# Deformable attention: steps of keys and values, clipped weights, and a new order of the loop

## The edit

The projection is applied to differences of neighbouring context columns instead of the columns (`STEP`), so that a clipped ramp, min(max(position - key, 0), 1), takes the place of the hat weight. VectorE makes such a tile in one pass from PSUM (23 tiles of 40); ScalarE makes the other 17 in two passes (relu(1 - relu(1 - x))). The bias of keys and values enters by a matmul of three bf16 rows (`BROW`), which GpSimd builds. Differences are made by VectorE for batches 0 and 1, by GpSimd for 2 and 3. GpSimd takes the split of three groups of positions instead of two, and two of the four weighted products. The loop runs in turns of 10 steps (all four batches and four heads), the samples of a turn in the next one. The last softmax is done in two halves.

```diff
+TURN = 2 * NK
+TWICE = ((1, 6), (0, 2, 4, 6, 8), (0, 2, 4, 6, 8), (0, 2, 4, 6, 8))
+BY_SCALAR = tuple(t % TURN in TWICE[t // TURN] for t in range(STEPS))
...
             power(LN_A)
+            bias_rows()
+            pool.wait_ge(loads["win"], 16)
+            steps(3)
+            steps(2)
+            pool.wait_ge(a_y, 2)
+            split(1)
             pool.wait_ge(a_y, 4)
             split(2)
             split(3)
...
+            for w in (1, 2):
+                pool.wait_ge(a_soft, 4 * w + 4)
+                for a in range(2):
+                    pool.tensor_tensor(VS[:, a, w], VS[:, a, w], over(SCO[:, a, w], HD, 2), ALU.mult).then_inc(a_mix, 1)
...
-                    def hat(v):
-
-                        act.wait_ge(a_abs, NK * v + RELU + 1)
-                        w = WT[:, v % 2, :, :, RELU, :]
-                        act.activation(w, w, ACT.Relu, scale=-1.0, bias=ones[:, 0:1]).then_inc(a_hat, 1)
+                    def rest_of(t):
+
+                        act.wait_ge(a_ix_ps, t + 1)
+                        if t >= 2 * TURN and not any(BY_SCALAR[t // TURN * TURN:t]):
+                            act.wait_ge(a_samp_ps, 4 * (t // TURN - 1))
+                        w, x = tile_of(t)
+                        act.activation(w, x, ACT.Relu, scale=-1.0, bias=ones[:, 0:1]).then_inc(a_rest, 1)
+
+                    def clipped(t):
+
+                        act.wait_ge(a_rest, by_scalar(t + 1))
+                        w = tile_of(t)[0]
+                        act.activation(w, w, ACT.Relu, scale=-1.0, bias=ones[:, 0:1]).then_inc(a_both, 1)
...
+            dve.wait_ge(loads["win"], 16)
+            dve.tensor_copy(STEP[:, :, :, :, 0].rearrange("p b j f -> p b f j"),
+                            WIN[:, :, 0:P].rearrange("p b (f j r) -> p b f j r", f=2, j=2)[:, :, :, :, 0]).then_inc(a_step, 1)
+            for b in range(2):
+                dve.tensor_tensor(STEP[:, b, :, :, 1:64], over_windows(WIN[:, b, :], 1), over_windows(WIN[:, b, :], 0),
+                                  ALU.subtract).then_inc(a_step, 1)
...
-                    dve.wait_ge(kvw_ps, 1)
-                    dve.wait_ge(loads["early_rows"], 16)
-                    for f in range(2):
-                        half = slice(64 * f, 64 * f + 64)
-                        ins = dve.tensor_tensor(KVW[half, 0:2, :, f, :], bank(WBANKS[0])[half].rearrange("p (j h n) -> p j h n", j=2, h=H),
-                                                over(row("bkv")[half].rearrange("p (h n) -> p h n", h=H), 2), ALU.add)
-                    ins.then_inc(kvw_first, 1)
                     positions(0)
                     dve.wait_ge(a_y, 1)
                     split(0)
...
+                    def clipped(t):
+
+                        dve.wait_ge(a_ix_ps, t + 1)
+                        if t >= 2 * TURN and all(BY_SCALAR[t // TURN * TURN:t]):
+                            dve.wait_ge(a_samp_ps, 4 * (t // TURN - 1))
+                        w, x = tile_of(t)
+                        dve.tensor_scalar(w, x, 0.0, 1.0, ALU.max, ALU.min).then_inc(a_w, 1)
...
-                    for step in range(2, 5):
-                        soften(2, step)
-                    taken(7, 0)
-                    taken(7, 1)
-                    soften(2, 5)
-                    soften(3, 0)
-                    soften(3, 1)
+                    soften(3, 0, 0)
+                    soften(3, 1, 0)
                     soften(2, 6)
                     for step in range(2, 7):
-                        soften(3, step)
+                        soften(3, step, 0)
+                    for step in range(7):
+                        soften(3, step, 1)
...
-                    def kv_windows(b):
-
+                    def kv_windows(b, some=range(2)):
+
+                        if b < 2:
+                            pe.wait_ge(a_step, 2 + b)
+                        else:
+                            pe.wait_ge(a_rp, 5 - b)
                         dst = bank(WBANKS[b])
-                        if b:
-                            pe.matmul(dst.rearrange("p (j n) -> p j n", j=2), ones[0:1, :],
-                                      bias_row[:, ROWS["bkv"]].unsqueeze(1).to_broadcast([1, 2, 2 * D]), start=True, stop=False)
-                        for j in range(2):
-                            ins = pe.matmul(dst[:, 2 * D * j:2 * D * j + 2 * D], WIN[:, b, QL * j:QL * j + P],
-                                            wkv, start=(b == 0), stop=(b == 0 or j == 1))
-                        ins.then_inc(kvw_ps, 1)
+                        for j in some:
+                            pe.matmul(dst[:, 2 * D * j:2 * D * j + 2 * D], STEP[:, b, j].rearrange("p f r -> p (f r)"),
+                                      wkv, start=(j == 0), stop=False)
+
+                    def kv_bias(b):
+
+                        pe.wait_ge(a_rp, 1)
+                        dst = bank(WBANKS[b])
+                        pe.matmul(dst.rearrange("p (j n) -> p j n", j=2), edge[:, 0:P],
+                                  BROW[:, :].unsqueeze(1).to_broadcast([3, 2, 2 * D]), start=False, stop=False)
+                        pe.matmul(dst[:, 0:2 * D], edge[:, P:2 * P], BROW[:, :], start=False, stop=True).then_inc(kvw_ps, 1)
...
-                    stay_warm(2, 4)
+                    kv_windows(0, (1,))
...
+                    kv_bias(0)
                     kv_windows(1)
+                    kv_bias(1)
+                    pe.wait_ge(a_y, 1)
+                    kv_windows(3)
+                    kv_bias(3)
                     pe.wait_ge(a_sel, 1)
                     for u in range(STEPS):
-                        v, k = u // NK, u % NK
+                        G, s_ = u // TURN, u % TURN
                         spread(u)
-                        if v >= 2 and k == 0:
-                            back(v - 2)
-                        if u == 0:
-                            pe.wait_ge(a_y, 1)
-                            kv_windows(3)
                         if u == 1:
                             pe.wait_ge(a_y, 4)
                             kv_windows(2)
-                        if u == 2:
+                            kv_bias(2)
+                        if u == 5:
                             queries()
-                        if v >= 1 and k in (1, 2):
-                            sample(v - 1, k - 1)
+                        if G >= 1:
+                            if s_ in (1, 3, 5, 7):
+                                sample(G - 1, s_ // 2)
+                            if s_ == 6:
+                                back(2 * G - 2)
+                        if G >= 2 and s_ == 0:
+                            back(2 * G - 3)
+                        if G == 3 and s_ == 8:
+                            sample(3, 0)
+                    back(5)
+                    sample(3, 1)
+                    sample(3, 2)
                     back(6)
-                    sample(7, 0)
-                    sample(7, 1)
-                    pe.wait_ge(a_abs, STEPS)
+                    sample(3, 3)
+                    tiles_read(STEPS)
                     stay_warm(2, 3)
                     back(7)
```

More of the change, by code:

```diff
@@ L86, in constants @@
     loc = np.where(rr[:, None] < 60, 64 * hf[:, None] + jq, odd)
-    mid = np.where(rr[:, None] < 60, 64 * hf[:, None] + jq // QL * QL + 14.96, odd)
+    mid = np.where(rr[:, None] < 60, 64 * hf[:, None] + jq // QL * QL + 15.5, odd)
+    first = np.tile((m % 64 == 0).astype(np.float32), (3, 1))
+    gap = np.tile((m == LEAD).astype(np.float32) - (m == LEAD - 1), (3, 1))
+    c["c_edge"] = bf16_bits(np.concatenate([first, gap], 1).astype(np.float32))
     c["c_place"] = np.concatenate([ref, fit, loc, mid, pick], 1).astype(np.float32)
@@ L276, in program @@
         WTF = sb("WTF", [P, 20480])[:, :]
-        WT = room(WTF, 5120)([P, 2, 4 * 4 * NK * QL]).rearrange("p a (h u k q) -> p a h u k q", h=4, u=4, k=NK)
+        WT = room(WTF, 10240)([P, 2, 4 * 8 * NK * QL]).rearrange("p a (h u k q) -> p a h u k q", h=4, u=8, k=NK)
         KEEP = sb("KEEP", [P, 5120])
-        first = room(WTF[:, 8192:20480], 12288)
+        first = room(WTF[:, 10240:20480], 10240)
+        TAIL = first([P, B, P])
         WIN = first([P, B, 160])
-        TAIL = first([P, B, P])
+        STEP = first([P, B, 2, 2, 64])
+        bias3 = first([P, 258])[0:3]
+        BREM, BTMP = first([P, 256])[0:3], first([P, 256])[0:3]
+        edge, BHI, BMD, BROW = (first([P, 128])[0:3].bitcast(BF16) for _ in range(4))
         DEV = first([P, 4, 256])
@@ L526, in halves_of, with over_windows @@
             return [BK[:, bk, 256 * h:256 * h + 256].rearrange("p (b n) -> p b n", b=2) for h, bk in enumerate((bk0, bk1))]
+        def over_windows(v, o):
+            ap = v[:, 0:P].rearrange("p (f j r) -> p j f r", f=2, j=2)
+            step = [list(d) for d in ap.ap]
+            step[-1][1] = 63
+            return bass.AP(tensor=ap.tensor, offset=ap.offset + o, ap=step)
         down_halves = [BK[:, 2:4, 0:P], BK[:, 4:7:2, 0:P]]
```

(119 more changed lines are left out.)

208 lines of the change are left out of this document (105 added, 103 removed).

## The program it belongs to

```python
K = jnp.einsum('bmd,ed->bme', k, Wk) + bk
V = jnp.einsum('bmd,ed->bme', v, Wv) + bv
Qp = jnp.einsum('bqd,ed->bqe', q, Wq) + bq
off = jnp.einsum('bqd,ed->bqe', Qp, Woff) + boff
...
loc_x = jnp.mod(ref + off + loc, sign_lens[:, None, None, None])
xg = loc_x / (key_len - 1) * 2.0 - 1.0
ix = ((xg + 1.0) * key_len - 1.0) / 2.0
x0 = jnp.floor(ix)
dx = ix - x0
...
sk = 0.5 * (w0 * _gather_pad0(Kh, i0) + w1 * _gather_pad0(Kh, i1))
sv = 0.5 * (w0 * _gather_pad0(Vh, i0) + w1 * _gather_pad0(Vh, i1))
scores = jnp.einsum('bhqd,bhqkd->bhqk', Qh / math.sqrt(HD), sk)
attn = jax.nn.softmax(scores, axis=-1)
ctx = jnp.einsum('bhqk,bhqkd->bhqd', attn, sv)
ctx = ctx.transpose(0, 2, 1, 3).reshape(Bq, Q, H * HD)
return jnp.einsum('bqd,ed->bqe', ctx, Wo) + bo
```

## Baseline

| what | value |
|---|---|
| time, median of 3 | 281.7 us (280.32 to 284.13) |
| the profiled execution | 281.98 us, span 280.2 us |
| first stage | from 0 to about 75 us of the span |
| TensorE busy, whole span | 254.9 us (91%) |
| VectorE / ScalarE / GpSimd busy, whole span | 179.3 / 124.8 / 60.3 us |
| granted TensorE clock, 20 to 30 us | 0.50 |
| granted TensorE clock, 35 to 50 us | 1.00 |
| first positions ready (L1136 ends) | 15.1 us |
| first sample (L1935) | 29.7 us |

### Its profile

One profiled execution on the slowest core, in us unless ns is written; L12 is line 12 of the kernel. 1 busy time (PEld: TensorE's weight loads), 2 busy tenths in 40 slices (PEclk: granted clock), 3 DMA queues, 4 the chain that ended last, 5 costly groups with the idle time before them and its releaser, 6 DMA issues.

```text
span 280.2 us, 5190 instructions
## 1 busy us (share of the span) xinstructions
PE 254.9 (91%) x2032; PEld 187.6 (67%) x2032; DVE 179.3 (64%) x488; ACT 124.8 (45%) x268; POOL 60.3 (22%) x80
## 2 busy tenths in 40 slices
PE   8998898788988988989999999887999889999995
PEld 8645666566755567434469556457787779999995
DVE  5880577686556844989985556879677954652111
ACT  1154787672345112433320694768326174233331
POOL 5069900000020005817621000140134001000000
PEclk9965699899799999799999999999999999999999
DMA  7962000000497040000000000000000000000000
GB/s 213 340 215 91 0 2 5 2 0 5 158 430 311 2 151 2 0 2 0 1 0 0 5 2 2 0 2 0 2 1 0 2 1 0 2 0 21 0 0 20
DMA packets 5678, 13.96 MB, mean 50 GB/s; under 512 B 2194, under 2 KB 3730, under 8 KB 5011
## 3 DMA queue, kind: packets, MB, share of 16 engines
q1 hardware_dynamic: 4208, 10.73, 10.5%
q10 hardware_dynamic: 1442, 2.87, 3.1%
HBM read 13.34 MB, written 0.26 MB: 49 GB/s over the span
## 4 chain that ended last, share of the span: by engine, by line
PE 62%; DVE 25%; ACT 5%; issue 4%; DMA 2%; POOL 1%; SPq 1%; DVEq 0%; ACTq 0%
PE BK L2120 9%; PE BK L2360 9%; PE BK L2345 7%; PE BK L1823 3%; PE BK L1935 3%; PE BK L1953 2%; PE BK L2197 2%; PE BK L1915 2%; PE BK L2148 2%; DVE WTF L1368 2%; PE BK L2070 2%; DMA boff_sb<-boff_dram 2%; ACT WTF L791 2%; DVE WTF L1223 2%; PE BK L2224 2%
## 5 line engine op out<-in xcount | busy, mean ns | idle before, releaser
L2360 PE MATMUL BK<-WTF 128*128 128x128 f32 x256 | 31.1, 275 | 2.3 <-DVE X L1713 2.3
L2360 PEld LDWEIGHTS BK<-WTF 128*128 128x128 f32 x256 | 30.7, 192 | 3.4 <-DVE X L1713 2.7
L2120 PE MATMUL BK<-XT,WTF 128*128 128x512 f32 x64 | 30.8, 623 | 0.1
L2345 PE MATMUL BK<-XT,WTF 128*128 128x256 f32 x128 | 30.4, 382 | 0.0
L949 ACT ACTIVATE WTF<-BK 128x512 f32<-128x512 f32 x32 | 18.9, 598 | 24.9 <-PE BK L2345 24.8
L791 ACT ACTIVATE WTF<-BK 128x512 f32<-128x512 f32 x40 | 22.5, 597 | 9.5 <-PE BK L1915 8.5
L1823 PE MATMUL BK<-ident 128*128 128x128 f32 x200 | 26.7, 286 | 0.0
L1823 PEld LDWEIGHTS BK<-ident 128*128 128x128 f32 x200 | 25.0, 200 | 2.1 <-issue 2.0
L2345 PEld LDWEIGHTS BK<-XT,WTF 128*128 128x128 f32 x128 | 23.0, 190 | 3.2 <-ACT WTF L949 0.6
L613 POOL TENSOR_TENSOR RSTD<-VE,MHALF 128x2 f32<-128x2 f32 x8 | 5.5, 706 | 83.4 <-DVE VE L1040 83.4
L1223 DVE TENSOR_SCALAR WTF<-WTF 128x512 f32<-128x512 f32 x32 | 14.6, 460 | 13.3 <-ACT WTF L791 12.8
(11 more groups left out here) (295 smaller groups left out, 463.0 us busy)
## 6 DMA issues: line engine op xcount, KB each, us to landing
WTF<-w_f_dram SPq DMA_DIRECT2D x2, 2048.0 KB, 14.2
WTF<-w_c_dram SPq DMA_DIRECT2D x1, 2048.0 KB, 7.5
decay<-c_decay_dram ACTq DMA_DIRECT2D x1, 1024.0 KB, 6.9
decay<-mask_q_dram SPq DMA_DIRECT2D x1, 1024.0 KB, 6.3
crows_sb<-c_rows_dram ACTq DMA_DIRECT2D x1, 544.0 KB, 7.8
w_e_sb<-w_e_dram SPq DMA_DIRECT2D x1, 480.0 KB, 4.0
w_b_sb<-w_b_dram SPq DMA_DIRECT2D x1, 384.0 KB, 5.5
WTF<-win_dram SPq DMA_DIRECT2D x1, 320.0 KB, 4.9
```

The lines of the kernel that those rows point to most:

```text
L2120: ins = pe.matmul(hbank(u), w_c1[:, o:o + P], XT[:, :], start=True, stop=True)
L2345: ins = pe.matmul(lane_bank(h, 2 + p)[:, 256 * i:256 * i + 256], w_f1[:, o:o + P], XT[:, lane_cols(h)], start=True, stop=True)
L2360: ins = pe.matmul(lane_bank(h, e % 2)[:, i * P:(i + 1) * P], GT[:, e % 2, j, b * P:(b + 1) * P], w, start=(j == 0), stop=(j == 3))
```

## Expected

No single engine was taken as the limit: TensorE waits for banks to be emptied, and weight tiles pass ScalarE, then VectorE. 281.7 - 3 - 1.7 - 1.5 + 1 = 276.5 us, range 270.5 to 282.5.

## Measured

Change in run time: -2.9%.

The kernel after takes 271.44 us (median of 4 executions, 269.64 to 274.51) beside 281.01 us for the kernel before (4 executions, 278.92 to 284.13). The ratio is 0.9705, 95% interval 0.9617 to 0.9792: faster by 3%, about 8 us.

A forecast was written before the change was run, and what follows sets the result against it.

The forecast's parts named there:

- the removed waits and slow clock: Attention stage: dropping the serial second pass of most tiles also removes an estimated 3 us of TensorE waits and slow clock.
- the spreads wait for the pass that empties the bank: Attention stage before the change: TensorE is busy mostly, but its spreads wait for the bank to be emptied; some 5 us idle.
- The order costs nothing there.: Start of the attention loop: the first sample comes five steps later, but spreads fill those steps, so no cost.
- The prices of the passes: Weight tiles: 34 ScalarE passes at 597 ns are 20 us; 23 VectorE passes from PSUM at an estimated 600 ns are 13.8.
- The last softmax by halves: Between last back and last context transposes: handling it per unit shortens the 6.4 us by about 1.7, half running ahead.
- The products moved to GpSimd: VectorE's weighted products: freeing VectorE of those that GpSimd takes saves 1.5 us.
- The added bias matmuls: TensorE: bias matmuls add about 1 us, part of it in time spent on warm-up matmuls before.
- this danger: Before the first spread: TensorE waits at half clock for GpSimd's rows, differences and splits, costing 5 us and more; slower by over 2%: 0.09.

## Looking back

### Why the prediction held in its range and where its steps missed

The forecast was 276.5 us, in a range of 270.5 to 282.5, with a chance of 0.44 for faster by over 2% and 0.47 for within 2%. The median of 271.4 us lies in the range, 5 us under the likeliest case, and the kernel is faster by 3%. At equal clock, read against a line of time over mean granted clock through 20 executions of the kernel before, it gained 5.5 us, where the terms of the forecast sum to 5.2. That these two are so close is in part luck: a gain of 1.7 us did not come, a cost of 1 us did not come either, and the passes, waits and copy together came to 3.9 us (5.5 without the 1.6 of the moved products) where 3 were forecast.

**The main cause is the new division of the weight passes**: 23 tiles in one VectorE pass straight from the bank, 17 in two ScalarE passes, in place of ScalarE over all 40 and then VectorE over 32. With the old division put back alone in the changed kernel it took 282.9 us, slower than the kernel before (2.0 us at equal clock) and 7.6 us slower at equal clock than the changed one. The new division alone in the kernel before (its projections stay, so it computes something else in this stage) took 275.7 us, 2.8 us faster at equal clock. The forecast gave this division 3 us, the removed waits and slow clock. The mechanism was right; the size holds in the old order alone, and in the new order the division carries 7.6 us.

**What stood behind the 3 us was misread in part.** The forecast said that the spreads wait for the pass that empties the bank. In the kernel before such waits show only at the weight loads of the spreads, 2.0 us in all. The largest wait of TensorE there was another, that the forecast did not name: the backs waited 3.9 us for the softmax to read the scores out of their bank. The changed kernel copies the scores out. That copy alone in the kernel before gained 1.1 us at equal clock, because the backs then waited 3.4 us for another VectorE result.

**"The order costs nothing there."** The forecast said that the first sample comes five steps later and that the steps fill with spreads. With the new passes this held. Two profiles have a clock of 1.00 up to the first sample, one of the kernel before with the scores copied, one of the changed kernel with its last softmax whole. It starts at 25.70 us in the first, at 25.72 in the second. With the old passes in the new order it did not hold: ScalarE was busy for 5.00 us of the 5 from 25 to 30 us, TensorE for 2.20, and the first sample came at 30.7 us. The forecast added its terms up as if each stood alone. All of the change but the passes is a gain of 2.7 us at equal clock with the new passes and a loss of 2.0 with the old ones. No run has the new order by itself.

**The prices of the passes were too low.** It took 600 ns for a VectorE pass from PSUM and 597 ns for each ScalarE pass, 13.8 and 20 us; the profile has 687 ns, and 685 and 713 ns, 15.3 and 23.6 us. The gain did not come from less VectorE work, which rose from 14.6 to 15.3 us on these tiles. What went is the handing over: VectorE waited 12.8 us for ScalarE's first passes before, 19.8 us with the old division in the new order, and never in the changed kernel, where it waits for TensorE (10.3 us). ScalarE's passes also fell from 48 to 34; which of the two weighs more, no run separates. For the VectorE pass, the Trainium skill, "VectorE: DVE Perf Modes", section "Why PSUM operands drop a tier", says that a PSUM operand holds an fp32 pass to the plain rate; the trace agrees in direction, 687 ns from PSUM for 460 ns in SBUF on the same 128x512 shape. For the ScalarE pass, the Trainium skill, "ScalarE: Activation LUTs", section "What ACT_TABLE_LOAD costs", says that each per-partition operand adds about 93 ns; the trace agrees, 685 ns with the column of ones as bias for 597 ns without.

**The last softmax by halves was given 1.7 us; it gave none.** This is the term that failed outright. With that softmax made whole again the kernel stayed at 5.5 us under the line, and its stretch from the last back's copy to the turned context was 3.66 us, by halves 3.90. Half 1 waited behind half 0 on VectorE. The stretch from the last back to the turned context did shrink, from 6.7 to 4.4 us, but not by the halves. In the profile before the clock was 0.52 from 71.0 to 74.4 us, where the last transposes stood 1.55 us behind 12 warm-up matmuls; two kernels with the same tail at a clock of 1.00, one with only the new passes and one with only the scores copied, took 5.6 and 5.2 us for it. Without those matmuls the kernel before was 1.2 us faster at equal clock, but its mean clock was 0.947 beside 0.966, and its median time was no shorter.

**The products moved to GpSimd were given 1.5 us and measured 1.6**, when put back alone. This term was right, and half of it lies in the tail, behind the last product of samples and queries.

**The added bias matmuls were charged 1 us, and they cost none.** They are 3.6 us on TensorE in place of 4.6 for the ones that they replace; eight warm-up matmuls ahead of the first positions, 1.05 us, went as well, as the forecast had it. TensorE did wait 1.7 us once for the bias rows of GpSimd, and the first spread came at 18.9 us for 15.2. The projections that had stood behind the first spread stand before it now, and at full clock the first sample starts at the same time as before. The forecast priced this danger at 285 us; it did not come.

**The clock** gave the rest, about 4 of the 9.6 us between the medians, and the forecast had only a part of its 3 us for it. This is where most of the 5 us under the likeliest case comes from. The kernel after ran at a mean clock of 0.983 and its two near relatives (products put back, softmax whole) at 0.972 and 0.973, beside 0.953 for the 12 executions of the kernel before that ran with these two. None of the 16 executions was under 0.96; of 20 executions of the kernel before 11 were at 0.957 or less. That the change raises the clock fits this, but no run isolates it.

### What to carry to other kernels

Where two engines work on each tile one after the other, ask first whether each can finish whole tiles alone, even at a higher price per pass (687 for 460 ns here): the waits that went were worth more than the dearer pass. A reordering and the passes that it runs with are to be priced together, not summed: the same rest of the change was worth 2.7 us with the new passes and cost 2.0 us with the old ones. Before a start or a tail is called shorter, compare it at the same clock: 29.7 and 28.3 us for the first sample became 25.70 and 25.72. A wait for a late engine names only the first thing that it is late with, and when it is removed the next one takes its place (3.9 us became 3.4).

### What the runs showed that was not expected

- One kernel's time follows its mean granted clock closely: 1.9 us for each 0.01 over 20 executions, from 276.3 us at 0.994 to 288.2 us at 0.928. A difference of 3 us between two medians of four executions is within what the clock does; at equal clock about 1 us can be read.
- Warm-up matmuls are not free when the work behind them is on the chain: 12 of them took 2.6 us at a clock of 0.52 and held the transposes back by 1.55 us. At a clock of 1.00 the same 12 took 1.5 us and held them back by 0.13 and 0.54 us.
- Eight bf16 bias matmuls with three rows were cheaper than three fp32 ones with one row (3.6 us for 4.6).
- A ScalarE pass in SBUF (713 ns) took longer than the same pass out of PSUM (685 ns).
